# Last feed-forward of a two-layer perceiver: the rounding of the expert weights goes from VectorE to ScalarE, and the subtraction of their low parts from GpSimd to VectorE

## The chip, the cores and the metric

One core of one Trainium2 chip runs the whole program in one launch. The metric is the device time in microseconds (us) of one execution. Engines are named as in the profile: PE is TensorE's matmul, PEld its weight load, DVE is VectorE, ACT is ScalarE, POOL is GpSimd, SP is SyncE, which here issues all the loads and stores.

## The reference, cut to what matters

The model has two layers of cross-attention, attention and feed-forward over 8 x 64 = 512 tokens of width 256. The change touches the last feed-forward, a mixture of 8 computed experts and 4 that pass their input through, two of twelve chosen per token:

```python
def _L1_ffn_ref(x, gate_w, expert_bias, w1, w2):
    logits = jnp.einsum('btd,ed->bte', x, gate_w) + expert_bias
    topk_logits, topk_idx = jax.lax.top_k(logits, TOP_K)      # 2 of 12
    topk_w = jax.nn.softmax(topk_logits, axis=-1)
    w = jnp.einsum('btk,btke->bte', topk_w, jax.nn.one_hot(topk_idx, E_TOT, dtype=x.dtype))
    w_ffn, w_zero = w[..., :E_FFN], jnp.sum(w[..., E_FFN:], axis=-1)
    h = jax.nn.silu(jnp.einsum('btd,efd->btef', x, w1))       # 256 -> 512
    y = jnp.einsum('btef,edf->bted', h, w2)                   # 512 -> 256
    return jnp.einsum('bte,bted->btd', w_ffn, y) + w_zero[..., None] * x
```

The kernel computes all 8 experts for all tokens and weights their outputs.

## The kernel before

Every engine has a program of its own, written out by hand, and the programs meet only in semaphores. An engine runs its instructions in order; one that waits holds up all behind it. PE writes into eight PSUM banks in a fixed order of jobs (`job_order`): job n uses bank n mod 8, and waits (`claim`) until the job eight places before it has been read out. In the last feed-forward the jobs of expert e are `("f1", e, 0..3)`, four chunks of the first layer (512 tokens each), and `("f2", e, 0..1)`, the two token halves of the second.

To keep float32 accuracy on PE's fast format, each operand is split in two: a high part rounded to `fp32r`, and a low part, the original minus the high part. One product is then three matmuls (`PASSES`, line 550). So an expert costs PE 24 matmuls of 512 columns in f1 and 48 of 256 columns in f2. For f1 and f2 of the weights of expert e:

- SP loads 1 MB of weights of expert e into `f_raw[e % 2]` (line 501), from e = 2 on only after the low part of expert e - 2 is ready (`f_w_low`).
- `split_weights(e)` on VectorE (line 1371) rounds the 128 x 2048 raw weights into `f_split[e % 3][0]` and signals `f_w_high`. From e = 3 on it first waits until f2 of expert e - 3, which used this slot, is done.
- GpSimd (line 2036) subtracts, `f_split[e % 3][1]` = raw - high, and signals `f_w_low`; PE waits for that before f1 of expert e. Expert 0 alone has its low part made on VectorE (line 1898). The three slots lie in KQV_r, CTX_r and RB_r: experts 0, 3, 6 use KQV_r, experts 1, 4, 7 CTX_r, and 2, 5 RB_r.

For the hidden units of expert e: ScalarE takes each f1 chunk from PSUM with SiLU (line 1302, into RC) and rounds it (line 1304, into BIG_r, signal `f_high`); VectorE subtracts (`low_hidden(e)`, line 1930, four times 128 x 512, signal `f_low`). PE waits for `f_low` of all four chunks before f2 of expert e. VectorE then adds f2's result, weighted, to X (line 1972), which frees its bank.

PE's order is f1(0), part of f1(1), then per step e: f1(e), f2(e-1). So f2(e-1) comes one f1 later than the hidden units that it reads. VectorE's order is, around the change:

```python
low_hidden(0)
split_weights(2)
# gate: some 20 small operations (lines 1950 to 1958), 4 larger (line 1960)
for e in range(1, NE + 1):
    if e < NE: low_hidden(e)          # from e = 2 on after f2(e-2)
    # for h in 0, 1: line 1972, adds f2(e-1, h)
    if e + 2 < NE: split_weights(e + 2)
```

Earlier, `split_weights(1)` stands behind `norm_half(0, "f_z")` and ahead of `low_outputs(3)` (line 1878), a subtraction that PE's `out_project(3)` waits for. On ScalarE, ahead of expert 1, the Exp of the gate (line 1296) needs a table load of its own, and SiLU another after it.

Of the kernel before, what the change touches and what calls it, by code (L numbers as in the profile page):

```python
# [47 lines left out]
ALU = mybir.AluOpType  # L48
ACT = mybir.ActivationFunctionType
# [9 lines left out]
NE = 8  # L59
# [197 lines left out]
def _build(nc, A, out, ctx):  # L257
# [5 lines left out]
    def S(name):  # L263
        if name not in sems:
            sems[name] = ctx.enter_context(nc.semaphore(name))
        return sems[name]
# [110 lines left out]
    f_raw = [RA[:, 2048 + 2048 * i:4096 + 2048 * i] for i in range(2)]  # L377
    f_slot = [KQVr[:], ctx_r, RBr[:, 0:4096]]
    f_split = [[r[:, 2048 * i:2048 * i + 2048] for i in range(2)] for r in f_slot]
# [31 lines left out]
    def over(ap, n):  # L411

        return ap.unsqueeze(1).to_broadcast([ap.shape[0], n, ap.shape[1]])
# [17 lines left out]
    def taken(name):  # L431
        return free[JOBS[name][0]]

    def finished(eng, name):

        b, u = JOBS[name]
        eng.wait_ge(full[b], u + 1)
        return psum[:, b, :]

    def written(eng, name):  # L440

        b, u = JOBS[name]
        eng.wait_ge(free[b], u + 1)
# [572 lines left out]
    def _(act):  # L1016
# [245 lines left out]
        def gate_input(h):  # L1262
            ps = finished(act, ("fT", h)).rearrange("p (c n) -> p c n", c=2)
            act.activation(FT[:, :, half[h]], ps, ACT.Copy)
            act.activation(x_split[0][:, :, half[h]], ps, ACT.Copy).then_inc(taken(("fT", h)), 1)
# [24 lines left out]
        norm(1)  # L1290
        gate_input(1)
        act.preload_act_table_set("silu_and_others")
        for e in range(NE):
            if e == 1:
                act.wait_ge(S("f_gap"), 1)
                act.activation(sm[:, 0:4], sm[:, 0:4], ACT.Exp).then_inc(S("f_exp"), 1)
            for f in range(4):
                ps = finished(act, ("f1", e, f))
                if e >= 2:
                    act.wait_ge(S("f_low"), 4 * e - 7 + f)  # L1300
                    finished(act, ("f2", e - 2, 1))
                act.activation(f_act[e % 2][:, f, :], ps, ACT.Silu).then_inc(taken(("f1", e, f)), 1)  # L1302
                written(act, ("f1", e, f))
                act.activation(f_hid[e % 2][0][:, f, :], f_act[e % 2][:, f, :], ACT.Copy)\  # L1304
                   .then_inc(S("f_high"), 1)


    @block.vector
    def _(dve):
# [38 lines left out]
        def norm_half(h, signal, src=X, dst=Z, gain=None, shift=None):  # L1348
            statistics(h, src)
            normalise(h, src, dst, norms[0], signal, gain, shift)  # L1350
# [12 lines left out]
            dve.wait_ge(S(signal), 2)  # L1363
            link(dve.tensor_tensor(Y[:], Z[:], over(row(bias), 4), ALU.add))

        def split_weights(e):

            dve.wait_ge(S(f"ld_f{e % 2}"), 16 * (e // 2 + 1))
            if e >= 3:
                finished(dve, ("f2", e - 3, 1))  # L1370
            dve.tensor_copy(f_split[e % 3][0], f_raw[e % 2]).then_inc(S("f_w_high"), 1)  # L1371

# [246 lines left out]
        def low_stream(h):  # L1621
            dve.wait_ge(S("e_x_high"), h + 1)
            ps = finished(dve, ("eT", h)).rearrange("p (c n) -> p c n", c=2)
            dve.tensor_tensor(x_split[1][:, :, half[h]], ps, x_split[0][:, :, half[h]], ALU.subtract)\
               .then_inc(taken(("eT", h)), 1)
# [210 lines left out]
        def biased(t):  # L1836
            p2 = PR[:, 2 * (t % 2):2 * (t % 2) + 2, :].rearrange("p a n -> p (a n)")
            if t >= 2:
                finished(dve, ("ePT", t - 2, 1))
            for bp in range(2):  # L1840
                for hp in range(2):
                    at = slice(hp * 64, hp * 64 + 64)
                    ps = finished(dve, ("eS", t, bp, hp)).rearrange("p (c n) -> p c n", n=SQ)
                    dst = p2.rearrange("p (c g n) -> p c g n", c=8, g=2)[at, :, bp, :]
                    dve.tensor_tensor(dst, ps[at], e_bias[at], ALU.add).then_inc(taken(("eS", t, bp, hp)), 1)  # L1845
                    written(dve, ("eS", t, bp, hp))
# [46 lines left out]
            dve.wait_ge(S("e_w_high"), i + 1)  # L1893
            dve.tensor_tensor(e_low[i], e_raw[i], e_high[i], ALU.subtract).then_inc(S("e_vo_low"), 1)
        low_stream(1)
        split_weights(0)
        dve.wait_ge(S("f_w_high"), 1)
        dve.tensor_tensor(f_split[0][1], f_raw[0], f_split[0][0], ALU.subtract).then_inc(S("f_w_low"), 1)
        biased(0)
        shift(0)  # L1900
        biased(1)
# [25 lines left out]
        def low_hidden(e):  # L1927
            for f in range(4):
                dve.wait_ge(S("f_high"), 4 * e + f + 1)
                dve.tensor_tensor(f_hid[e % 2][1][:, f, :], f_act[e % 2][:, f, :],  # L1930
                                  f_hid[e % 2][0][:, f, :], ALU.subtract).then_inc(S("f_low"), 1)

        low_outputs(2)
        norm_half(0, "f_z")
        split_weights(1)
        low_outputs(3)
        low_input(0)
        add_outputs(1)
# [5 lines left out]
        dve.tensor_tensor(sm[:, 0:4], m8[:, :, 1], m8[:, :, 0], ALU.subtract).then_inc(S("f_gap"), 1)  # L1944
        link(dve.tensor_copy(i8f[:, :, 0:2], i8[:, :, 0:2]))
        low_hidden(0)
        split_weights(2)
        dve.wait_ge(S("ld_iota12"), 16)
        dve.wait_ge(S("f_exp"), 1)
        link(dve.tensor_scalar(sm[:, 4:8], sm[:, 0:4], 1.0, None, ALU.add))  # L1950
# [12 lines left out]
        for e in range(1, NE + 1):  # L1963
            if e < NE:
                if e >= 2:
                    finished(dve, ("f2", e - 2, 1))
                low_hidden(e)
            for h in range(NH):
                name = ("f2", e - 1, h)
                ps = finished(dve, name).rearrange("p (c n) -> p c n", c=2)  # L1970
                for t in (2 * h, 2 * h + 1):
                    ins = dve.scalar_tensor_tensor(out=X[:, t, :], in0=ps[:, t % 2, :],
                                                   scalar=wgt[:, t, e - 1:e],
                                                   in1=X[:, t, :], op0=ALU.mult, op1=ALU.add)
                ins.then_inc(taken(name), 1)
                written(dve, name)
            if e + 2 < NE:
                split_weights(e + 2)


    @block.gpsimd
    def _(pool):
        def attention(p, n_h, n_s, m0):
            def block_diagonal(b):

                if b >= 2:
                    finished(pool, (p + "S", b - 2, n_s - 1))
                if b % 4 == 0:
                    written(pool, (p + "q", b // 4))
                tok = slice(b * SQ, (b + 1) * SQ)  # L1990
                for c in range(2):
                    ins = pool.tensor_tensor(QD[:, b % 2, c, 0:n_h, :], over(FV[:, c, tok], n_h),  # L1992
                                             each(hmask[:, m0:m0 + n_h], SQ), ALU.mult)
                ins.then_inc(S(p + "_qd_ready"), 1)

            def divisors(b):

                for s in range(n_s):
                    if b >= 2:
                        finished(pool, (p + "PT", b - 2, s))  # L2000
                    pool.wait_ge(S(p + "_rinv"), n_s * b + s + 1)
                    for j in (2 * s, 2 * s + 1):
                        ins = pool.tensor_scalar(inv_diag[p][:, b % 2, j, :], ident[:], rinv[:, b % 2, j:j + 1], None,  # L2003
                                                 ALU.mult)
                    ins.then_inc(S(p + "_diag"), 1)

            block_diagonal(0)
            for b in range(1, NB):
                block_diagonal(b)
                divisors(b - 1)  # L2010
                if p == "d" and b in (3, 5):
                    low_part((b - 3) // 2)
            divisors(NB - 1)

        def low_part(i):

            pool.wait_ge(S("e_w_high"), i + 1)
            pool.tensor_tensor(e_low[i], e_raw[i], e_high[i], ALU.subtract).then_inc(S("e_w_low"), 1)

        pool.wait_ge(S("ld_hmask"), 16)  # L2020
        pool.wait_ge(S("ld_ident"), 16)
        attention("a", 4, 2, 0)
        for q, name in ((0, "ffn_w1"), (1, "ffn_w2")):
            pool.wait_ge(S("ld_" + name), 16)
            src = RC[:, 2048 * q:2048 * q + 2048].bitcast(U16)[:, 0::2]
            pool.tensor_copy(low_half[:, q, :], src).then_inc(S("low_halves"), 1)
        for h in range(NH):
            for b, dst, turned in (("bqs", FV, Y), ("bks", FK, Z)):
                written(pool, (b, h))
                d = dst[:, :, half[h]]  # L2030
                pool.tensor_tensor(d, d, turned[:, tiles[h], :], ALU.add)\
                    .then_inc(S("b_qk"), 1)
        attention("d", 8, 4, 4)
        for e in range(1, NE):
            pool.wait_ge(S("f_w_high"), e + 1)
            pool.tensor_tensor(f_split[e % 3][1], f_raw[e % 2], f_split[e % 3][0], ALU.subtract)\  # L2036
                .then_inc(S("f_w_low"), 1)


def _bucket(rel, num_buckets=32, max_distance=128):  # L2040
# [95 lines left out]
```

## Time and profile before

| what | value |
|---|---|
| median of 3 runs | 611.08 us (610.78 to 611.44) |
| the profiled execution | 611.43 us, of which 609.3 us are the span of its instructions |
| last feed-forward (from some 509 us in the span) | about 100 us |
| f1 of expert 3 starts | 541.95 us in the span |
| PE busy over the whole span | 548.6 us (90%) |

Times below are microseconds from the span's start. A row of a timeline gives start, duration, engine, line, operation, output<-inputs, shapes and count; behind it, in brackets, the idle time before it and what ended that. Several instructions of one kind in a row are merged. PE's matmuls overlap: their starts tell the rate, their durations do not. "PEclk" is the clock that TensorE was granted, 1.00 being 2.4 GHz and 0.50 being 1.2 GHz.

### The profile page before, as it was taken

To read this page: it belongs to the slowest core of one execution; us is meant where nothing else is said; L and a number is where in the kernel's file an instruction comes from. 1 tells how busy PE (TensorE), PEld (TensorE's weight loads), DVE (VectorE), ACT (ScalarE), POOL (GpSimd) and SP (SyncE) were. 2 spreads that over 40 slices of the span, in tenths; PEclk is the share of its full clock that TensorE was granted. 3 is DMA by queue.
4 is the path that set the end of the run, shared out by engine and by line. 5 is a ranking of instruction groups with operands and counts; after the bars stand their busy time and mean duration, and the time that the engine had idled before them with its cause. 6 is when DMAs were issued, how large, how long until landed. Compare 5 with 4: busy or idle time off the path is not lost.

```text
span 609.3 us, 12864 instructions
## 1 busy us (share of the span) xinstructions
PE 548.6 (90%) x5114; PEld 479.0 (79%) x5114; DVE 443.2 (73%) x1183; ACT 273.3 (45%) x565; POOL 137.6 (23%) x147
## 2 busy tenths in 40 slices
PE   5699999799899968998998898997899968989997
PEld 4489888698775757787787788887789868879987
DVE  3877688778873875566974588767697875899763
ACT  3355556542346673663312544453234314824350
POOL 0233332220010100000002766863000011345330
PEclk9969999989799997889999999999999979989999
DMA  8940000000020003000009000000020002222101
GB/s 281 413 165 2 1 3 1 4 1 1 2 69 2 1 2 86 4 2 2 2 9 403 3 2 0 2 1 2 1 71 1 3 1 72 69 70 77 63 0 36
DMA packets 8394, 29.36 MB, mean 48 GB/s; under 512 B 1808, under 2 KB 3472, under 8 KB 6032
## 3 DMA queue, kind: packets, MB, share of 16 engines
q1 hardware_dynamic: 8336, 28.55, 13.1%
q8 instruction: 41, 0.67, 0.4%
q14 instruction: 17, 0.14, 0.1%
HBM read 28.02 MB, written 0.52 MB: 47 GB/s over the span
## 4 chain that ended last, share of the span: by engine, by line
PE 67%; DVE 19%; ACT 5%; issue 4%; DMA 2%; SPq 1%; POOL 1%; DVEq 0%; ACTq 0%
PE psum L550 18%; PE psum L531 13%; PE psum L591 7%; PE psum L649 6%; PE psum L634 6%; PE psum L577 4%; DVE RC L1470 4%; PE psum L562 4%; PE psum L621 3%; PE psum L541 2%; DMA RA<-in_q_w 2%; ACT RC L1050 2%; DVE PR L1568 1%; DVE PR L1845 1%; PE psum L718 1%
## 5 line engine op out<-in xcount | busy, mean ns | idle before, releaser
L1050 ACT ACTIVATE RC<-BIG,nbias 128x2048 bf16<-128x2048 uint16 x31 | 62.0, 2001 | 28.4 <-DVE nbias L1418 24.8
L1470 DVE TENSOR_SCALAR RC<-BIG,cand 128x2048 bf16<-128x2048 uint16 x93 | 64.4, 749 | 0.0
L1992 POOL TENSOR_TENSOR KQV<-FV,hmask 128x256 f32<-128x256 f32 (+1 forms) x32 | 28.7, 921 | 137.0 <-DVE FV L1645 112.3
L562 PEld LDWEIGHTS psum<-onesb,RC 128*128 128x128 bf16 x1488 | 43.4, 96 | 16.6 <-issue 8.5
L649 PE MATMUL psum<-KQV 128*128 128x256 f32 x192 | 52.7, 401 | 1.8 <-issue 1.8
L562 PE MATMUL psum<-onesb,RC 128*128 128x1 bf16 x1488 | 45.6, 164 | 8.2 <-DVE RC L1470 6.4
L1086 ACT ACTIVATE PR<-PR,nmx 128x256 f32<-128x256 f32 x64 | 32.0, 500 | 42.1 <-DVE nmx L1573 42.1
L1930 DVE TENSOR_TENSOR BIG_r<-RC,BIG_r 128x512 fp32r<-128x512 f32 x32 | 40.7, 1312 | 8.1 <-ACT BIG_r L1304 8.1
L2003 POOL TENSOR_SCALAR BIG<-ident,rinv 128x128 f32<-128x128 f32 x64 | 37.9, 605 | 33.5 <-DVE rinv L1550 32.6
L649 PEld LDWEIGHTS psum<-KQV 128*128 128x128 f32 x192 | 34.2, 196 | 6.9 <-issue 3.9
L1302 ACT ACTIVATE RC<-psum 128x512 f32<-128x512 f32 x32 | 19.1, 596 | 37.8 <-PE psum L550 36.1
L2003 POOL TENSOR_SCALAR FK<-ident,rinv 128x128 f32<-128x128 f32 x32 | 20.6, 654 | 64.4 <-DVE rinv L1550 64.4
L531 PE MATMUL psum<-FT,RC 128*128 128x256 f32 x128 | 31.7, 402 | 3.6 <-DVE RC L1511 2.2
L1540 DVE COPY PT<-psum 128x512 f32<-128x512 f32 x48 | 32.9, 687 | 2.1 <-PE psum L634 1.4
L2036 POOL TENSOR_TENSOR CTX_r<-RA,CTX_r 128x2048 fp32r<-128x2048 f32 x3 | 14.2, 4721 | 89.5 <-DVE CTX_r L1371 89.5
L634 PEld LDWEIGHTS psum<-BIG,PR 128*128 128x128 f32 x256 | 33.1, 192 | 1.6 <-issue 0.2
L1568 DVE CUSTOM_DVE_ANT_0 PR<-psum,RB,rany 128x256 f32<-128x256 f32 x64 | 28.3, 478 | 7.2 <-PE psum L634 7.0
L634 PE MATMUL psum<-BIG,PR 128*128 128x128 f32 x256 | 33.4, 275 | 0.0
L531 PE MATMUL psum<-FT,RA 128*128 128x256 f32 x112 | 27.4, 396 | 5.4 <-ACT FT L1039 5.4
L531 PE MATMUL psum<-CTX,RA 128*128 128x256 f32 x128 | 31.9, 393 | 0.0
L1032 ACT ACTIVATE lnv<-mv,eps 128x2 f32<-128x2 f32 x20 | 5.9, 293 | 56.9 <-DVE mv L1327 53.7
L531 PEld LDWEIGHTS psum<-FT,RC 128*128 128x128 f32 x128 | 24.4, 197 | 8.8 <-DVE RC L1511 3.6
(266 smaller groups left out, 1343.4 us busy)
## 6 DMA issues: line engine op xcount, KB each, us to landing
RA<-in_fw SPq DMA_DIRECT2D x8, 1024.0 KB, 4.9
RC<-in_ffn_w SPq DMA_DIRECT2D x2, 1024.0 KB, 11.5
RA<-in_lin_w SPq DMA_DIRECT2D x2, 1024.0 KB, 18.3
CTX<-in_ctx SPq DMA_DIRECT2D x1, 1792.0 KB, 16.1
rows<-in_rows SPq DMA_DIRECT2D x1, 1674.0 KB, 6.9
RB<-in_mask SPq DMA_DIRECT2D x2, 512.0 KB, 5.6
RC<-in_eq_w SPq DMA_DIRECT2D x1, 1024.0 KB, 4.9
RC<-in_ek_w SPq DMA_DIRECT2D x1, 1024.0 KB, 7.0
```

The costliest lines, as they stand in the source:

```text
L531: ins = pe.matmul(ps[:, c, :], w[:, k, (c0 + c) * P:(c0 + c + 1) * P], src[:, k, tok], start=(k == 0), stop=(k == 1))
L550: ins = pe.matmul(dst, lhs(a), rhs(b), start=(first and n == 0), stop=(last and n == 2))
L562: ins = pe.matmul(ps[:, q:q + 1], smask[:, q, i * P:(i + 1) * P], onesb[:], start=(i == 0), stop=(i == 15))
L591: ins = pe.matmul(ps[:, j, :], hid[:, k, at:at + P], w2[:, k, :], start=(k == 0), stop=(k == 2 * n_f - 1))
L634: ins = pe.matmul(ps[:, at:at + P], PR[:, (n_s * b + s) % 4, at:at + P], inv_diag[p][:, b % 2, 2 * s + pr, :], start=True, stop=True)
L649: ins = pe.matmul(ps[:, pr * 256:(pr + 1) * 256], QD[:, i % 2, c, 2 * jj:2 * jj + 2, :], KT[:, i % 2, c, :], start=True, stop=True)
L1050: act.activation(smask[:, 0, :], KEY[:, 0, :], ACT.Sign, bias=nbias[:], accum_out=signs[:])\
L1470: dve.tensor_scalar(smask[:, q, :], key(q, phase), cand[:, q:q + 1], None, ALU.is_lt)\
L1540: dve.tensor_copy(PT[:, n % 4, :], ps).then_inc(taken((p + "PT", b, s)), 1)
L1568: ins = dve.tensor_tensor_reduce(PR[:, n % 4, pr * 256:(pr + 1) * 256], ps[:, pr, :], d_mask[:, i, :], rany[:, i:i + 1], -3.0e38, ALU.add, ...
L1930: dve.tensor_tensor(f_hid[e % 2][1][:, f, :], f_act[e % 2][:, f, :], f_hid[e % 2][0][:, f, :], ALU.subtract).then_inc(S("f_low"), 1)
L2003: ins = pool.tensor_scalar(inv_diag[p][:, b % 2, j, :], ident[:], rinv[:, b % 2, j:j + 1], None, ALU.mult)
```

## The change

From expert 2 on, ScalarE rounds the weights (an ACTIVATE Copy), with the same wait for the slot, behind its own work on expert e - 2; VectorE makes the low parts, for experts 1 to 7 too, between `low_hidden(e-2)` and the adding of f2(e-3). VectorE still rounds experts 0 and 1. GpSimd has nothing left to do in this stage.

```diff
@@ scalar
+        def round_weights(e):
+            act.wait_ge(S(f"ld_f{e % 2}"), 16 * (e // 2 + 1))
+            if e >= 3:
+                finished(act, ("f2", e - 3, 1))
+            act.activation(f_split[e % 3][0], f_raw[e % 2], ACT.Copy).then_inc(S("f_w_high"), 1)
+
         for e in range(NE):
             if e == 1:
                 act.wait_ge(S("f_gap"), 1)
...
                 act.activation(f_hid[e % 2][0][:, f, :], f_act[e % 2][:, f, :], ACT.Copy)\
                    .then_inc(S("f_high"), 1)
+            if e + 2 < NE:
+                round_weights(e + 2)
@@ vector
-        def split_weights(e):
+        def round_weights(e):
 
             dve.wait_ge(S(f"ld_f{e % 2}"), 16 * (e // 2 + 1))
-            if e >= 3:
-                finished(dve, ("f2", e - 3, 1))
             dve.tensor_copy(f_split[e % 3][0], f_raw[e % 2]).then_inc(S("f_w_high"), 1)
+
+        def low_weights(e):
+
+            dve.wait_ge(S("f_w_high"), e + 1)
+            dve.tensor_tensor(f_split[e % 3][1], f_raw[e % 2], f_split[e % 3][0], ALU.subtract)\
+               .then_inc(S("f_w_low"), 1)
...
-        split_weights(0)
-        dve.wait_ge(S("f_w_high"), 1)
-        dve.tensor_tensor(f_split[0][1], f_raw[0], f_split[0][0], ALU.subtract).then_inc(S("f_w_low"), 1)
+        round_weights(0)
+        low_weights(0)
...
         norm_half(0, "f_z")
-        split_weights(1)
+        round_weights(1)
+        low_weights(1)
         low_outputs(3)
...
         low_hidden(0)
-        split_weights(2)
+        low_weights(2)
         dve.wait_ge(S("ld_iota12"), 16)
         dve.wait_ge(S("f_exp"), 1)
...
                 low_hidden(e)
+                if e + 2 < NE:
+                    low_weights(e + 2)
             for h in range(NH):
...
-            if e + 2 < NE:
-                split_weights(e + 2)
@@ gpsimd
-        for e in range(1, NE):
-            pool.wait_ge(S("f_w_high"), e + 1)
-            pool.tensor_tensor(f_split[e % 3][1], f_raw[e % 2], f_split[e % 3][0], ALU.subtract)\
-                .then_inc(S("f_w_low"), 1)
```

## Rows read from the trace of the kernel before

**Rows 1.** The page: busy time, share and instructions of each engine.
```profile
PE 548.6 (90%) x5114; PEld 479.0 (79%) x5114; DVE 443.2 (73%) x1183; ACT 273.3 (45%) x565; POOL 137.6 (23%) x147
```

**Rows 2.** Timeline of PE, from 505 us to the end.
```profile
505.42 0.35 PE L550 MATMUL psum<-RB_r,BIG_r 128*128 128x256 f32 x1 [1.65 <-DVE BIG_r L1878]
...
527.72 0.40 PE L550 MATMUL psum<-FV_r,RB_r 128*128 128x512 f32 x1
...
532.96 0.39 PE L550 MATMUL psum<-FV_r,RB_r 128*128 128x512 f32 x1
533.97 6.01 PE L550 MATMUL psum<-CTX_r,BIG_r 128*128 128x256 f32 x48 [0.62 <-DVE BIG_r L1930]
541.95 0.50 PE L550 MATMUL psum<-FV_r,KQV_r 128*128 128x512 f32 x1 [1.96 <-POOL KQV_r L2036]
...
599.76 5.92 PE L550 MATMUL psum<-CTX_r,BIG_r 128*128 128x256 f32 x48
```

**Rows 3.** Busy time by stretch: f1 of expert 3, f1 of 5, f2 of 4.
```profile
541.95:549.13 7.18, 7.18 (x25) 5.75 (x25) 6.43 (x10) 3.59 (x6) 2.44 (x1) 0.76 0.44 146
...
566.10:571.57 5.47, 5.47 (x27) 4.51 (x25) 4.62 (x4) 3.60 (x6) 2.98 (x1) 1.00 0.01 2
571.57:577.32 5.75, 5.75 (x49) 5.75 (x48) 4.78 (x6) 1.33 (x3) 1.64 (x1) 1.00 0.01 3
```

**Rows 4.** Stretches of one microsecond, PE alone: PE busy, PEclk, DMA share, GB/s.
```profile
543.00:544.00 1.00, 1.00 (x4) 0.50 0.77 188
```

**Rows 5.** Timeline of POOL in the last feed-forward: experts 2 and 3.
```profile
522.47 4.63 POOL L2036 TENSOR_TENSOR RB_r<-RA,RB_r 128x2048 fp32r<-128x2048 f32 x1 [17.73 <-DVE RB_r L1371]
536.95 4.94 POOL L2036 TENSOR_TENSOR KQV_r<-RA,KQV_r 128x2048 fp32r<-128x2048 f32 x1 [9.85 <-DVE KQV_r L1371]
```

**Rows 6.** Timeline of DVE, 503 to 544 us.
```profile
503.98 1.29 DVE L1878 TENSOR_TENSOR BIG_r<-psum,BIG_r 128x512 fp32r<-128x512 f32 x2 [3.87 <-ACT BIG_r L1260]
...
520.56 0.69 DVE L1930 TENSOR_TENSOR BIG_r<-RC,BIG_r 128x512 fp32r<-128x512 f32 x1 [0.46 <-ACT BIG_r L1304]
521.17 1.22 DVE L1371 CAST RB_r<-RA 128x2048 fp32r<-128x2048 f32 x1
522.31 0.16 DVE L1950 TENSOR_SCALAR sm<-sm 128x4 f32<-128x4 f32 x1
...
522.72 4.41 DVE L1952 TENSOR_TENSOR sm<-sm 128x4 f32<-128x4 f32 x1
...
531.42 2.50 DVE L1930 TENSOR_TENSOR BIG_r<-RC,BIG_r 128x512 fp32r<-128x512 f32 x4
533.83 1.78 DVE L1972 SCALAR_TENSOR_TENSOR X<-psum,wgt,X 128x256 f32<-128x256 f32 x4
535.65 1.23 DVE L1371 CAST KQV_r<-RA 128x2048 fp32r<-128x2048 f32 x1
536.79 6.86 DVE L1930 TENSOR_TENSOR BIG_r<-RC,BIG_r 128x512 fp32r<-128x512 f32 x4
```

**Rows 7.** Timeline of ACT around expert 1, 519 to 529 us.
```profile
519.90 0.63 ACT L1304 ACTIVATE BIG_r<-RC 128x512 fp32r<-128x512 f32 x1
520.55 1.28 ACT L1296 ACT_TABLE_LOAD   x1
...
523.36 0.60 ACT L1302 ACTIVATE RC<-psum 128x512 f32<-128x512 f32 x1
...
527.44 0.63 ACT L1304 ACTIVATE BIG_r<-RC 128x512 fp32r<-128x512 f32 x1
529.31 0.60 ACT L1302 ACTIVATE RC<-psum 128x512 f32<-128x512 f32 x1 [1.23 <-PE psum L550]
```

**Rows 8.** By line: engine, operation, count, duration in ns (min/median/max), first and last start.
```profile
L1177 ACT ACTIVATE PT<-RC x1: 1902/1902/1902, 215.7 to 215.7; 128x2048 f32<-128x2048 f32 x1
...
L1898 DVE TENSOR_TENSOR KQV_r<-RA,KQV_r x1: 2291/2291/2291, 447.0 to 447.0; 128x2048 fp32r<-128x2048 f32 x1
```

**Rows 9.** The page: the loads of the expert weights, KB each, us to landing.
```profile
RA<-in_fw SPq DMA_DIRECT2D x8, 1024.0 KB, 4.9
```

## The prediction, made before the changed kernel ran

> **What bounds the kernel now.** I read the page's busy times first: PE 90%, VectorE 73%, ScalarE 45%, GpSimd 23% [rows 1]. PE is the engine to watch, and what a change is worth is how much of PE's idle or slow time it removes. So next PE's own timeline of the last feed-forward. From the start of f1 of expert 2 at 527.72 [rows 2] the order is f1(2), f2(1), f1(3), f2(2) and so on to f2(7). Undisturbed, at full clock, an f1 takes 5.47 and an f2 5.75 [rows 3]. From 527.72 to the start of f2(7) at 599.76 [rows 2] PE took 72.04. Six f1 and six f2 without a pause would be 6 x 5.47 + 6 x 5.75 = 67.32. The loss is 4.72, and it lies in three places:
>
> - f2(1) was due at 527.72 + 5.47 = 533.19 and began at 533.97, after a wait for VectorE's low parts of the hidden units [rows 2]: 0.78.
> - f1(3) was due 5.75 later, at 539.72, and began at 541.95, after a wait for GpSimd's low part of expert 3 [rows 2]: 2.23.
> - f1(3) itself took 7.18 instead of 5.47, with a mean clock of 0.76 [rows 3], and in its second microsecond 0.50, that is 1.2 instead of 2.4 GHz [rows 4]. The engine had just stood idle for 1.96 [rows 2]: 1.71.
>
> 0.78 + 2.23 + 1.71 = 4.72, as above. From 549.13 on every f1 and f2 takes its 5.47 and 5.75 (one of each in [rows 3]), so nothing is to be had there: PE is the bound.
>
> Why are expert 3's weights late? In VectorE's timeline a subtraction of 128 x 4 numbers that has hardly any work in it takes 4.41, from 522.72 to 527.13 [rows 6]; GpSimd's subtraction runs from 522.47 to 527.10 [rows 5]. Four `low_hidden` pieces take 2.50 at 531.42, but 6.86 at 536.79 [rows 6], while GpSimd works from 536.95 to 541.89 [rows 5]. So VectorE's operations with two inputs in SBUF stand still while GpSimd's subtraction runs. The first such stall delays the gate, and with it `low_hidden(1)`, the adding of expert 0, and the rounding of expert 3 (535.65). Then GpSimd needs 4.94 more. Both late starts of PE come from the one stall at 522.72 and the length of GpSimd's operation.
>
> **Prices of the parts.**
>
> - Removed: GpSimd's seven subtractions, 4.6 to 4.9 each [rows 5], and all stalls that they cause.
> - Removed from VectorE: the roundings of experts 2 to 7, six of 1.22 [rows 6].
> - Added on VectorE: seven subtractions of 128 x 2048 in SBUF. The same operation on the same shape is in the trace, for expert 0: 2.29 [rows 8].
> - Added on ScalarE: six copies of 128 x 2048 from SBUF to SBUF. None with an `fp32r` output is in the trace. The bound below is a float32 operation of that shape, 1.90 [rows 8]; above, four times the 128 x 512 `fp32r` copy of 0.63 [rows 7], 2.5. I take 1.90, as the longer instruction pays the fixed part once.
> - Moved on SP's queue: the load of expert e waits for the low part of expert e - 2. Nothing else stands behind these waits but the stores at the end. A load takes 4.9 [rows 9]; the margins follow below.
>
> The Trainium skill, "ScalarE: Activation LUTs", section "Rules for kernel authors", speaks against the move: simple arithmetic belongs on VectorE, which is faster. The trace agrees as to the size (1.90 against 1.22), and by that rule alone, if each of the six roundings lay on PE's path, the kernel would lose 6 x 0.68 = 4.1 and keep 0.6 of the gain.
>
> **The new timetable, step by step.** *Expert 1, ahead of the stage.* VectorE now goes on with the low part right behind the rounding, from about 500.1 to 502.4. Next on VectorE is line 1878, which began at 503.98 after 3.87 of idle time, waiting for ScalarE [rows 6]. Cost: nothing, margin 1.5.
>
> *Expert 2.* ScalarE's last copy for expert 0 ends at 520.53 [rows 7]; rounding 2 runs from about 520.45 to 522.35. It holds up the table load of the gate's Exp (520.55 before, [rows 7]), so ScalarE's work on expert 1 (from 523.36) begins 1.8 later, and its last copy ends at 528.07 + 1.8 = 529.9 instead of 528.07 [rows 7]. VectorE ends `low_hidden(0)` at 521.25 [rows 6], waits till 522.4 for ScalarE, and subtracts until 524.7. That is ready for f1(2) at 527.72, before which GpSimd was done only at 527.10. The gate began at 522.31 [rows 6] and now begins 2.3 later; but line 1952 takes some 0.17, like its neighbours (0.16 for line 1950, [rows 6]), instead of 4.41, a gain of 4.24. So `low_hidden(1)` begins at 531.42 + 2.3 - 4.24 = 529.5 and ends at 532.0. ScalarE's last piece (529.9) is there before VectorE gets to the fourth (531.3). f2(1) is due at 533.19: margin 1.2, and the 0.78 is gone.
>
> *Expert 3.* ScalarE rounds from 529.9 to 531.7; the slot is free, since f2(0) ended before 527.72, and the raw weights were asked for after the low part of expert 1, some 27 earlier. VectorE subtracts from 532.0 to 534.3, then adds expert 0 (1.78, [rows 6]) until 536.1. f1(3) is due at 533.19 + 5.75 = 538.94 and needs the weights (margin 4.6) and the banks that adding expert 0 frees (margin 3). ScalarE's SiLU of f1(2), before from 529.31 on [rows 7], begins 2.4 later and ends near 536.5; `low_hidden(2)` ends near 538.5, and f2(2) needs it at 538.94 + 5.47 = 544.4. So PE doesn't pause, the 2.23 is gone, and with no idle time ahead of f1(3) I take its clock to stay at 1.00, as it does through all later, unbroken stages [rows 3]: the 1.71 is gone.
>
> *Experts 4 to 7.* Call T the start of f1(e-1), also the end of f2(e-3), for which rounding e waits. ScalarE rounds until T + 1.9, and only then takes up the chunks of f1(e-1), the first of which is finished at T + 1.4. VectorE subtracts until T + 4.3, adds expert e - 3 until T + 6.1, makes `low_hidden(e-1)` until about T + 8.6. PE needs the weights at T + 11.22 (margin 6.9), the first bank freed by the adding at T + 11.22 as well (freed at T + 5.2, margin 6), and the hidden units at T + 16.7 (margin 8). The load of expert e goes out with the low part of e - 2, two steps earlier, so it lands 4.9 later, still some 13 before it is read. Busy time per step of 11.22: VectorE 2.3 + 2.5 + 1.8 = 6.6, ScalarE 8 x 0.6 + 1.9 = 6.7. PE stays the bound, and all of the added work lies beside it.
>
> **Sum.** -0.78 - 2.23 - 1.71 = -4.72; what follows the last f2, one adding and the stores, is unchanged. The profiled execution took 611.43, 0.35 above the median of 611.08; its span of 609.3 would become 604.6 and its time 606.7. Against the median: 611.08 - 4.72 = 606.4, or 0.8% less. 0.2% (1.2) is what a measurement of this kernel can tell from no change.
>
> **The rivals.**
>
> 1. *The clock's 1.71 doesn't come back*: the granted clock falls elsewhere in this stage, or the fall wasn't caused by the pause. For it: a pause of 1.65 before 505.42 [rows 2] was followed by f2-like matmuls at full rate, so a pause doesn't always bring the fall. Against it: the fall comes right behind the longest pause of the stage, and nowhere else from 505 on. It gives 611.08 - 3.01 = 608.1. Chance 0.10.
> 2. *f2(1) is still late.* Rounding 2 stands ahead of the table loads and ahead of the gate. Up to 1.2 more there is covered; the upper price of 2.5 uses up 0.6 of that. If subtraction and rounding both took 1 longer than I say, f2(1) would keep 0.8 of its lateness: 607.2. Chance 0.06.
> 3. *Slower: the adding on VectorE, which now stands behind ScalarE's rounding, becomes PE's bound.* VectorE holds the adding of expert e - 3 until ScalarE has rounded and it has subtracted; PE's f1(e) wants the bank. The point from which this decides is 4.2 + 6.0 = 10.2 for rounding and subtraction together, instead of 4.2; from there each microsecond costs four (experts 4 to 7), and past 11.4 the gain is used up. At 12, say as much as GpSimd took for each of the two and a stall behind each, it would be 606.4 + 4 x 1.8 = 613.6. Only an operation that is several times slower than its row does this. Chance 0.04.
> 4. *The gain is eaten on the way*: each rounding lies on PE's path, which is the rule above as a mechanism of this kernel: 606.4 + 6 x 0.68 = 610.5, no change. The margins of 4.6 and 6.9 speak against it. Chance 0.04.
>
> **How the numbers follow.** The forecast has 0.76. Its own range is 606.0 to 606.9: the runs before lie within 0.3 of their median, and the starts that I read may be off by some tenths. The whole range takes in rivals 1 and 2 and leaves out 3 and 4 and a little at the low end: 605.7 to 608.4. Faster by over 0.2%: 0.76 + 0.10 + 0.06 = 0.92, less 0.02 for a larger price in rival 2: 0.90. Same: 0.04 + 0.01 = 0.05. Slower: 0.04 + 0.01 = 0.05.
>
> **What would show it.** GpSimd idle after the end of the cross-attention. On ScalarE six Copies of 128 x 2048 of about 1.9, the first at 520.5. On VectorE seven subtractions of 2.3, line 1952 at 0.2, every `low_hidden` piece at 0.7. On PE no idle time and a clock of 1.00 from 506 to the end, f1(3) at 538.9 and f2(7) at 595.0. It is wrong if PE waits anew for `f_w_low` or `f_low`, or for a bank that VectorE's adding frees, or if the clock is below 1.00 in the stage without a pause ahead of it.

## The result, and the profile after

| | before | changed |
|---|---|---|
| first comparison, median (lowest to highest) | 612.48 (610.78 to 617.46), 17 executions | 611.34 (607.21 to 612.56), 17 executions |
| ratio | | 0.9948, 95% interval 0.9922 to 0.9973 |
| all executions of this study whose clock is listed, mean | 614.5, of 57 | 609.5, of 31 |

The changed kernel is faster, but 611.34 lies far above the forecast 606.4 and outside the range of 605.7 to 608.4. By the ratio the gain is 0.5%, at most 0.8%, where 0.8% had been forecast. And the kernel before, over 17 executions, is not at 611.08 but at 612.5. So two things are to be explained: what the stage gained, and where the rest of the time went.

The changed kernel's profiled execution took 612.53, 1.10 more than that of before, and its span is 610.4. Yet the last feed-forward went as forecast. PE's waits from 505 us on first (who waited for whom, us in total, times, longest):

```profile
PE psum L550 <- DVE BIG_r L1891: 1.6, 1, 1.6
```

Line 1891 is the old 1878, the wait of `out_project(3)`; it answers to the 1.65 at 505.42 of [rows 2]. The waits of 0.62 and 1.96 are gone. PE's timeline has f2(0), f2(1) and f2(2) one f1 apart:

```profile
511.26 0.35 PE L550 MATMUL psum<-RB_r,BIG_r 128*128 128x256 f32 x1 [1.64 <-DVE BIG_r L1891]
...
527.80 5.92 PE L550 MATMUL psum<-KQV_r,BIG_r 128*128 128x256 f32 x48
...
539.02 5.92 PE L550 MATMUL psum<-CTX_r,BIG_r 128*128 128x256 f32 x48
...
550.24 5.92 PE L550 MATMUL psum<-RB_r,BIG_r 128*128 128x256 f32 x48
...
600.87 5.92 PE L550 MATMUL psum<-CTX_r,BIG_r 128*128 128x256 f32 x48
```

The last row is f2(7). I call S the time from the first matmul of `out_project(3)` to the first of f2(7). Before it is 599.76 - 505.42 = 94.34 [rows 2]; now 600.87 - 511.26 = 89.61. That is 4.73 less, where 4.72 had been worked out. f1(3), 7.18 long before [rows 3], takes 5.47 at a clock of 1.00. The rows are f1(3) and f2(2), with the busy time of PE, PEld, DVE, ACT and POOL, then PEclk, DMA share and GB/s:

```profile
544.82:550.29 5.47, 5.47 (x26) 4.51 (x26) 3.27 (x4) 5.16 (x7) 0.00 (x0) 1.00 0.01 3
550.29:556.04 5.75, 5.75 (x50) 5.75 (x49) 3.18 (x6) 1.34 (x3) 0.00 (x0) 1.00 0.48 180
```

VectorE's timeline, against [rows 6]: the low part of expert 2 takes 2.29, line 1952 (now 1965) 0.16 instead of 4.41, four pieces of `low_hidden` 2.50 each time.

```profile
504.85 1.22 DVE L1378 CAST CTX_r<-RA 128x2048 fp32r<-128x2048 f32 x1
506.11 2.29 DVE L1383 TENSOR_TENSOR CTX_r<-RA,CTX_r 128x2048 fp32r<-128x2048 f32 x1
509.82 1.29 DVE L1891 TENSOR_TENSOR BIG_r<-psum,BIG_r 128x512 fp32r<-128x512 f32 x2 [1.43 <-ACT BIG_r L1260]
...
528.20 2.29 DVE L1383 TENSOR_TENSOR RB_r<-RA,RB_r 128x2048 fp32r<-128x2048 f32 x1 [1.11 <-ACT RB_r L1298]
530.41 0.16 DVE L1963 TENSOR_SCALAR sm<-sm 128x4 f32<-128x4 f32 x1
...
530.82 0.16 DVE L1965 TENSOR_TENSOR sm<-sm 128x4 f32<-128x4 f32 x1
...
535.28 2.50 DVE L1942 TENSOR_TENSOR BIG_r<-RC,BIG_r 128x512 fp32r<-128x512 f32 x4
537.69 2.29 DVE L1383 TENSOR_TENSOR KQV_r<-RA,KQV_r 128x2048 fp32r<-128x2048 f32 x1
539.89 1.78 DVE L1987 SCALAR_TENSOR_TENSOR X<-psum,wgt,X 128x256 f32<-128x256 f32 x4
541.71 2.50 DVE L1942 TENSOR_TENSOR BIG_r<-RC,BIG_r 128x512 fp32r<-128x512 f32 x4
```

And ScalarE, against [rows 7, 8]: the rounding at 1.90, the table load behind it, expert 1's work after that.

```profile
526.27 1.90 ACT L1298 ACTIVATE RB_r<-RA 128x2048 fp32r<-128x2048 f32 x1
528.19 1.28 ACT L1303 ACT_TABLE_LOAD   x1
...
531.00 0.60 ACT L1309 ACTIVATE RC<-psum 128x512 f32<-128x512 f32 x1
```

So the stage gave its 4.73, and the span grew by 1.1 all the same. The 5.84 that are missing lie ahead of S: `out_project(3)` starts at 511.26 instead of 505.42, although the edits touch nothing there but the low part of expert 1 at its very end (the 1.43 of idle time ahead of line 1891 above is what is left of the 3.87 in [rows 6]). TensorE's granted clock tells where. In the stretch 200 to 300 us it was 0.93 before and is 0.88 now. In the next it was 1.00 and is 0.98. In all, the time at the lower clock ahead of S was 44.4 before and is 58.0 now; half of the 13.6 between them is 6.8, somewhat more than the 5.84. The rows have PE's busy time, then PEclk, DMA share, GB/s. Before:

```profile
100.00:200.00 100.00, 91.09 (x897) 0.93 0.04 12
200.00:300.00 100.00, 88.00 (x913) 0.93 0.06 15
300.00:400.00 100.00, 93.20 (x642) 1.00 0.16 64
```

The changed kernel:

```profile
100.00:200.00 100.00, 90.96 (x930) 0.93 0.04 12
200.00:300.00 100.00, 88.36 (x904) 0.88 0.06 15
300.00:400.00 100.00, 93.28 (x606) 0.98 0.16 64
```

### The profile page after: what moved, and what is told of

Same layout as the page of the kernel before. It is cut to its first block, busy times and chain, and to the rows that moved or that the text cites. A ratio compares the mean times of both kernels' runs of the same rounds, so it can differ in the third digit from the quotient of the medians.

```text
span 610.4 us, 12864 instructions
## 1 busy us (share of the span) xinstructions
PE 553.0 (91%) x5114; PEld 482.8 (79%) x5114; DVE 427.7 (70%) x1184; ACT 282.4 (46%) x571; POOL 103.8 (17%) x140
## 4 chain that ended last, share of the span: by engine, by line
PE 75%; DVE 16%; ACT 5%; issue 4%; DMA 0%; SPq 0%; DVEq 0%; ACTq 0%
PE psum L550 21%; PE psum L531 15%; PE psum L591 7%; PE psum L649 6%; PE psum L634 5%; PE psum L577 4%; PE psum L562 4%; DVE RC L1483 4%; PE psum L541 3%; PE psum L621 3%; PE psum L718 1%; ACT RC L1050 1%; DVE PR L1581 1%; PE psum L522 1%; DVE PR L1858 1%
## 5 line engine op out<-in xcount | busy, mean ns | idle before, releaser
L1050 ACT ACTIVATE RC<-BIG,nbias 128x2048 bf16<-128x2048 uint16 x31 | 62.0, 2001 | 30.7 <-DVE nbias L1431 27.0
L531 PE MATMUL psum<-FT,RC 128*128 128x256 f32 x128 | 31.6, 401 | 3.6 <-DVE RC L1524 2.2
L531 PE MATMUL psum<-FT,RA 128*128 128x256 f32 x112 | 29.6, 420 | 5.5 <-ACT FT L1039 5.5
L634 PE MATMUL psum<-BIG,PR 128*128 128x128 f32 x256 | 33.4, 275 | 0.0
L591 PE MATMUL psum<-RC,BIG 128*128 128x256 f32 x128 | 32.1, 406 | 0.0
L531 PEld LDWEIGHTS psum<-FT,RA 128*128 128x128 f32 x112 | 22.6, 209 | 10.2 <-ACT FT L1039 6.9
L577 PE MATMUL psum<-RA,CTX 128*128 128x256 f32 x128 | 30.5, 381 | 0.0
```

What stands on the lines that cost most here:

```text
L531: ins = pe.matmul(ps[:, c, :], w[:, k, (c0 + c) * P:(c0 + c + 1) * P], src[:, k, tok], start=(k == 0), stop=(k == 1))
L577: ins = pe.matmul(ps[:, kt, :], CTX[:, k, at:at + P], wv[:, k, :], start=(k == 0), stop=(k == 1))
L591: ins = pe.matmul(ps[:, j, :], hid[:, k, at:at + P], w2[:, k, :], start=(k == 0), stop=(k == 2 * n_f - 1))
L634: ins = pe.matmul(ps[:, at:at + P], PR[:, (n_s * b + s) % 4, at:at + P], inv_diag[p][:, b % 2, 2 * s + pr, :], start=True, stop=True)
L1050: act.activation(smask[:, 0, :], KEY[:, 0, :], ACT.Sign, bias=nbias[:], accum_out=signs[:])\
```

## The experiments

All times here are against the same program's own S, and against the executions of the kernel before made with them on the same chip.

**The changed kernel again, unedited (e1_again).**

> The changed kernel once more, nothing edited. Stretch S is the time from the first matmul of out_project(3) (505.42 before, 511.26 after) to the first matmul of f2(7): 94.34 before, 89.61 after. Theory A (the change does in S what was forecast, and what is off is the time ahead of S, in which TensorE's granted clock falls at other places in each execution): S = 89.6 again, the time ahead of S anywhere from 501 to 507, no engine's waits changed there. Rival B (the changed program costs something ahead of S, or makes the clock fall there): time ahead of S again near 511 and the same falls of the clock as in the first profile of the changed kernel.

S was 601.12 - 511.51 = 89.61. Median 607.63 of 8 executions against 616.48 of 17 of before, ratio 0.9853 (0.9819 to 0.9887): a gain of 1.5%, three times that of the first comparison, with the same two programs, and the two intervals do not overlap. The time ahead of S in its profile was 511.5, with the clock at the same levels in the same stretches as in the first profile, 0.88 from 200 to 300. On this point the theory (501 to 507) missed and the rival was met. e7 to e9 below bear on which of the two is right.

**ScalarE rounds, GpSimd still subtracts (e2_round_only).**

```diff
             if e:
+                return          # low_weights on VectorE for expert 0 alone
...
+        for e in range(1, NE):  # GpSimd, as before
+            pool.wait_ge(S("f_w_high"), e + 1)
+            pool.tensor_tensor(f_split[e % 3][1], f_raw[e % 2], f_split[e % 3][0], ALU.subtract)\
+                .then_inc(S("f_w_low"), 1)
```

> ScalarE rounds as in the change, GpSimd subtracts as before. If GpSimd's subtraction and the stalls behind it were the whole cost: the gate stalls as before, and GpSimd now starts on expert 3 right behind ScalarE's rounding, at about S-time of low_hidden(1), so that low_hidden(1) ends some 5 late: S of 96 to 100, more than the 94.34 of before. If moving the rounding away from VectorE is what helps: S of 93 or less.

S was 602.78 - 505.85 = 96.93, 2.6 more than before. Median 615.36, ratio 0.9998 (0.9972 to 1.0024). VectorE's and then GpSimd's timeline, and PE's wait:

```profile
524.39 3.10 DVE L1965 TENSOR_SCALAR sm<-sm 128x4 f32<-128x4 f32 x1 [2.70 <-ACT sm L1303]
...
532.19 6.83 DVE L1944 TENSOR_TENSOR BIG_r<-RC,BIG_r 128x512 fp32r<-128x512 f32 x4
```
```profile
522.85 4.62 POOL L2051 TENSOR_TENSOR RB_r<-RA,RB_r 128x2048 fp32r<-128x2048 f32 x1 [17.69 <-ACT RB_r L1298]
532.19 5.08 POOL L2051 TENSOR_TENSOR KQV_r<-RA,KQV_r 128x2048 fp32r<-128x2048 f32 x1 [4.72 <-ACT KQV_r L1298]
```
```profile
539.08 7.76 PE L550 MATMUL psum<-CTX_r,BIG_r 128*128 128x256 f32 x48 [5.30 <-DVE BIG_r L1944]
```

GpSimd's subtraction for expert 3 now begins in the same moment as `low_hidden(1)`, which takes 6.83 instead of 2.50, and f2(1) waits 5.30 for it. f2(1) itself takes 7.76, at a clock that fell during this wait (0.63 from 536 to 537 us, 0.50 from there to 543). So moving the rounding alone is no gain: an earlier GpSimd only hits a worse moment.

**All on VectorE (e3_vector_all, and again e9_vector_all2).**

```diff
-            if e + 2 < NE:          # ScalarE
-                round_weights(e + 2)
...
+            if e >= 3:              # VectorE, in round_weights
+                finished(dve, ("f2", e - 3, 1))
...
         low_hidden(0)
+        round_weights(2)
         low_weights(2)
...
                 if e + 2 < NE:
+                    round_weights(e + 2)
                     low_weights(e + 2)
```

> VectorE rounds and subtracts, ahead of adding the outputs; ScalarE as before, GpSimd does nothing. If only GpSimd's absence counts: S = 89.6 as in the changed kernel, since VectorE's work per step, 6.6 + 1.2 = 7.8, still fits into 11.22. If ScalarE's help is needed: PE waits for the low parts, S of 91 or more.

> All of the weights' work on VectorE, a second time. Theory A: S = 89.6 and the same mean as e8_again2 within the scatter of 1 to 2. If ScalarE's share were worth something outside S: more than 2 slower than e8_again2.

S was 601.04 - 511.43 = 89.61 and 595.97 - 506.35 = 89.62. Medians 610.3 and 609.95, ratios 0.9893 (0.9846 to 0.9939) and 0.9926 (0.9887 to 0.9965). Against the changed kernel measured beside it, it is 1.8 slower by the means in e3 (609.9 against 608.1 in e1) and 1.3 in e9 (609.8 against 608.5 in e8). By the medians the second difference is 2.35, so there the expectation's sign of a share outside S was met. But nine of its 18 executions lie at 606.2 to 608.1 and nine at 612.1 to 613.1, the same two groups as the changed kernel's (see below). S is equal to 0.01. So in the stage the help of ScalarE is worth nothing that can be measured; what counts there is that GpSimd is silent.

**One more copy ahead of rounding 2 (e4_twice).**

```diff
+            if e == 2:
+                act.activation(PT[:].rearrange("p a n -> p (a n)"), f_raw[e % 2], ACT.Copy)
```

> The changed kernel with one more copy of 128 x 2048 on ScalarE ahead of the rounding of expert 2 (into a tile that nothing reads any more). It tests the margin of 1.2 that I worked out for f2(1): 1.9 more on ScalarE makes f2(1) 0.7 late, S = 90.3. If the margin was larger than worked out: S = 89.6. If ScalarE isn't on the way at all: S = 89.6 too.

S was 600.07 - 509.74 = 90.33, that is 0.72 more than the changed kernel. The copy took 1.90, so 1.2 of it was covered, as worked out. Median 608.44, ratio to before 0.9888 (0.9847 to 0.9930). PE's timeline shows the wait:

```profile
538.12 6.00 PE L550 MATMUL psum<-CTX_r,BIG_r 128*128 128x256 f32 x48 [0.45 <-DVE BIG_r L1944]
```

**TensorE's pauses ahead of the stage filled, in both kernels (e5_fill_before, e6_fill_after).** The results of the added matmuls are overwritten.

```diff
+FILL = {0: 22, 12: 12, 15: 7}
...
+        def busy(at, n):
+            for _ in range(n):
+                pe.matmul(at, ident[:], ident[:], start=True, stop=True)
...
                 ps = claim(pe, ("cnt", s))
+                busy(ps[:, 0:P], FILL.get(s, 0))
...
             ps = claim(pe, ("bOT", t))
+            busy(ps[:, 0:P], (7, 0, 3, 28)[t])
...
+            # likewise 6 ahead of ("cr", 0), 12 of ("c1", 1, 0, 0), 20 of ("dq", 0),
+            # 18 of turned(3), 18 and 12 of out_project(2) and (3)
```

> The kernel before, with small matmuls of the identity (results overwritten) put into TensorE's longest pauses ahead of the last feed-forward: first search, retention, the router, the start of the cross-attention, the last output projections. Theory A (total time differs from execution to execution by where the granted clock falls ahead of the last feed-forward): less time at the lower clock than the 48.5 of the profile of before, a total below 611 and a smaller spread than 6.8 over the runs. Rival B (the spread has another cause): time at the lower clock less, spread and total as before. S (first matmul of out_project(3) to first of f2(7)) stays 94.3.

> The changed kernel with the same filling matmuls. Theory A: S = 89.6, and now the medians of this and of e5_fill_before differ by the 4.7 forecast for the stage, give or take 1.5. Rival B (the change costs or saves something ahead of S): the difference of the medians stays 3 or less, or grows to 8, as in the two comparisons so far.

Each execution lists its span and its mean clock c. As the clock has two levels, 1.0 and 0.5, the time at the lower one is 2 x (1 - c) x span. The filling brought its mean down from 54.3 to 24.7 (before) and from 50.5 to 23.8 (changed). But the added matmuls cost at least what that gave back: medians 616.33 and 612.18, against 612.50 for the kernel before; ratios 1.0027 (0.9992 to 1.0062) and 0.9985 (0.9956 to 1.0014). And the spread did not shrink: 612.1 to 619.7, with one execution of 621.4 beyond it, and 607.8 to 616.5. In these two points the expectation of the theory failed. The difference of the medians is 4.15, of the means 3.8 (3.3 without the 621.4), inside the 4.7 give or take 1.5. S of e5 was 603.38 - 510.64 = 92.74, of e6 599.93 - 510.30 = 89.63. For e5 the expectation had said 94.3, and this missed too, for a reason: PE's pause of 1.96 ahead of f1(3) is there, but the clock didn't fall behind it.

```profile
547.17 0.50 PE L555 MATMUL psum<-FV_r,KQV_r 128*128 128x512 f32 x1 [1.96 <-POOL KQV_r L2053]
```

f1(3) as one stretch:

```profile
547.17:552.64 5.47, 5.47 (x24) 1.00 0.58 195
```

**The kernel before again (e7_before_again), and the changed one a third time (e8_again2).**

> The kernel before, unedited, for a second profile. Theory A: S = 94.3 again, with the pause of 2.0 before f1(3) and 1.7 to 3.4 lost to the clock in it, depending on where the fall lies; the time ahead of S may differ from 505.4 by some us. Rival B: 505.4 again within 0.5.

> The changed kernel a third time, for its profile and for more pairs of medians. Theory A: S = 89.6; time at the lower clock, over all executions, some 50 as in before less the 3.4 of f1(3), and means over executions that differ from before by 4.7, give or take the 1 to 2 that the clock ahead of S scatters. Rival B (the change moves the clock's falls ahead of S to the better, as the 8.9 between the medians of e1_again could mean): a difference of 7 or more again.

e7: S = 600.53 - 506.20 = 94.33, one execution of 612.20. e8: S = 597.97 - 508.35 = 89.62; median 607.60 of 6 against 616.56 of 17, a difference of 9 by the medians, 6.2 by the means, ratio 0.9897 (0.9847 to 0.9946). Here too the difference of medians came out as the rival had it, that of the means did not. e7 reached S 0.8 later than the first profile of the same kernel, past the 0.5 that the rival allowed. What tells most are two profiles side by side: e7, the kernel before, and e9, all on VectorE. They happen to have the same clock in every stretch ahead of S, and there they take the same time. e7:

```profile
0.00:100.00 100.00, 87.58 (x879) 0.95 0.35 132
100.00:200.00 100.00, 92.63 (x905) 0.91 0.04 12
200.00:300.00 100.00, 88.00 (x921) 0.93 0.06 15
300.00:400.00 100.00, 93.23 (x643) 1.00 0.16 64
400.00:505.00 105.00, 92.17 (x1124) 0.97 0.04 12
```
```profile
506.20 0.36 PE L550 MATMUL psum<-RB_r,BIG_r 128*128 128x256 f32 x1 [1.64 <-DVE BIG_r L1878]
```

e9:

```profile
0.00:100.00 100.00, 87.62 (x876) 0.95 0.35 132
100.00:200.00 100.00, 92.64 (x906) 0.91 0.04 12
200.00:300.00 100.00, 87.97 (x923) 0.93 0.07 15
300.00:400.00 100.00, 93.18 (x643) 1.00 0.16 64
400.00:505.00 105.00, 92.32 (x1128) 0.97 0.04 12
```
```profile
506.35 0.36 PE L550 MATMUL psum<-RB_r,BIG_r 128*128 128x256 f32 x1 [1.65 <-DVE BIG_r L1890]
```

The spans are 610.1 and 605.5: 4.6 less, all of it in S (94.33 against 89.62). No profile of the changed kernel itself has the clock of a profile of before. But in the nine profiles without added matmuls, of both kinds of kernel, the start of S goes with the time at the lower clock ahead of it, as the granted clock of each trace has it:

| time at the lower clock ahead of S | S starts at |
|---|---|
| 44.4 | 505.42 (before), 505.85 (e2) |
| 47.8 | 506.20 (e7), 506.35 (e9) |
| 51.2 | 508.35 (e8), 509.74 (e4) |
| 54.6 | 511.43 (e3) |
| 58.0 | 511.26 (changed), 511.51 (e1) |

With half of the first column taken off, the starts lie between 482.2 and 484.1 instead of 505.4 and 511.5.

## Why the prediction was wrong

**The stage's waits went as forecast.** GpSimd's subtraction did hold up VectorE's operations, and with it gone both waits of PE went. f2(1) and f1(3) start when due; the rounding on ScalarE takes 1.90, the subtraction on VectorE 2.29; the margin of f2(1) is 1.2 (e4). S fell by 4.73 against 4.72, and was 89.6 in all of the six profiles of kernels without GpSimd in the stage and without an added copy there. Rivals 2, 3 and 4 did not come about. The Trainium skill's rule in "ScalarE: Activation LUTs", "Rules for kernel authors", names adding, multiplying and the like; carried over to this copy, it would have kept the rounding on VectorE. By S, e3 and e9 show that it is neither better nor worse there, since both engines had room.

**What failed: the sum's last line, "against the median: 611.08 - 4.72".** It took three executions of 610.78 to 611.44 for the kernel's time, and their scatter, 0.3, for that of the forecast ("the runs before lie within 0.3 of their median"; "0.2% (1.2) is what a measurement of this kernel can tell from no change"). Over 57 executions the kernel before has a mean of 614.5 and reaches from 610.8 to 618.0: the three were at its lower edge. Nor was the time ahead of the stage a constant that could be left out of the sum. It was 505.4 and 506.2 in two profiles of before, and 511.3, 511.5 and 508.4 in three of the changed kernel.

**Both kernels have two groups of times, some 5 apart.** All executions on record of the kernel before and of the changed one, by their times:

| kernel, executions | lower group | between | upper group |
|---|---|---|---|
| before, 75 | 36: 610.8 to 613.2, mean 611.9 | 9: 614.0 to 614.8 | 30: 616.3 to 618.0, mean 617.1 |
| changed, 31 | 15: 606.2 to 608.2, mean 607.3 | 4: 609.4 to 610.2 | 12: 611.1 to 612.8, mean 612.1 |

Group against group, the changed kernel is faster by 4.6 and by 4.9, close to the 4.73 of S. But a median jumps from one group to the other with the share of the executions in each. In the first comparison 9 of 17 of before were in the lower group and 5 of 17 of the changed kernel, whose median of 611.34 belongs to its upper group; so the medians differ by 1.1 only. In e1 it was 4 of 17 against 6 of 8, and they differ by 8.9. The forecast, 606.4, was one number for a time that has two.

**What scatters is the time at the lower clock.** In 57 executions of before the time at the lower clock is 54.3 on average, in 31 of the changed kernel 50.5. If a microsecond there costs half of one, subtracting half of it from each execution's time takes out the clock: 587.3 (standard error 0.14) before, 584.2 (0.18) after, with a scatter of one execution of 1.0 instead of 2.5. The two groups, 5 apart before that, come to lie within 0.8 of each other (587.0 and 587.8 before, 584.2 and 584.5 after). The difference, 3.1, is the 0.78 + 2.23 = 3.0 of the pauses. The other part is the clock: 54.3 - 50.5 = 3.8 less time at the lower level, where f1(3) had 3.4 of it (7.18 - 5.47 = 1.71, twice); that is 1.9 us of the time. Both together make 5.0, which by this way of reckoning is bound to be the difference of the means (614.5 - 609.5). It agrees with the forecast of 4.7, but in part by luck: the single comparisons gave 3.1 (means of the first), 7.5 (e1) and 6.2 (e8), and 3.1 and 7.5 lie further apart than executions that scatter by 2 to 2.6, each for itself, would bring about. They were made at different times, e1 and e8 on different chips. So something beyond the single execution sets the share in each group, and the runs don't show what. It isn't steadily the changed program: its share in the lower group was below that of before in the first comparison and above it in e1 and e8.

**Two smaller steps.** That the clock of f1(3) falls because of the pause before it is right in the two profiles of before (e7 has 7.18 too) and wrong in e5, whose last feed-forward is that of before, and where the same pause of 1.96 was followed by 5.47. Rival 1 was therefore put too narrowly: the 1.71 is not there in every execution of before. And the rows that I read to say that a pause doesn't always bring a fall (the 1.65 before 505.42) ought to have led to the question of how often the other pauses ahead of the stage bring one.

**What stays open.** Why the clock falls at one pause in one execution and not in the next wasn't settled. The traces have one hint. The first fall of the clock comes at 30.7, 31.1, 31.5 and 31.6 in the four profiles that reach S by 506.4, and at 32.1 to 33.4 in the five that reach it at 508.35 or later. So the group of an execution may be laid down early, by when the clock changes against the program's own course. This is a correlation in nine profiles; nothing was run that varied it. Halving the time at the lower clock (e5, e6) left the total's spread as it was, so how the rest of the spread comes about was not shown either.

## What to carry to other kernels

Work out a stage's gain from its own start and end marks, and check it there; here that was right to 0.01. For the total, first find out what the kernel's time does from execution to execution, and put that scatter into the range: a baseline of three executions can sit at its edge. Where the times fall into groups, compare group with group, as the median tells mostly how many executions each group got. If TensorE stands still often and shortly, a change of less than a per cent needs such a comparison, or profiles with the same clock in the stretch ahead; here, dozens of executions alone still left the single comparisons between 3.1 and 7.5.

## What the runs showed of the hardware

- A GpSimd subtraction with inputs in SBUF also stopped a VectorE operation with a single SBUF input: in e2 a tensor_scalar of 128 x 4 numbers took 3.10, until GpSimd ended at 527.47, instead of 0.16. The Trainium skill, "SBUF — State Buffer", section "Who interferes with whom", names tensor_scalar among the operations that can, for operands that meet its conditions, use the port pair shared with GpSimd, and says that the second to come blocks for the whole instruction. The trace agrees: GpSimd had begun first, at 522.85.
- When both start together, at 532.19 in e2, VectorE's second piece waits: it took 5.02, all four of `low_hidden(1)` 6.83 instead of 2.50, while GpSimd's own operation grew from 4.62 to 5.08 only.
- ScalarE's copies weren't touched: 128 x 2048 took 1.90 to 1.92 in all six of the changed kernel, beside VectorE's work, and 128 x 512 took 0.63 in e2 as ever, also while GpSimd worked (four between 532.62 and 536.70).
- On one core, the time at the lower clock went from 47.5 (c = 0.961, a span of 609.1) to 61.6 (c = 0.950, 615.9) within 17 executions of the same program.
